# Relative-position attention on one Trainium2 core: bias bands and probabilities moved by halves of 64 rows

## The chip, the cores and the metric

The kernel runs on one NeuronCore of a Trainium2 chip. The metric is the device time of one launch in microseconds (us), the median of several runs. "Before" is the kernel as it stands, "after" the kernel with the change.

## The reference, cut to what matters

The model is one decoder layer over 8 batches of 512 tokens with 256 features: a self-attention with clipped relative positions, a linear cross-attention with an MLP, and a feed-forward with block quantization. The change touches the self-attention alone:

```python
MAX_REL = 20                                   # 16 heads of 16 features
idx = jnp.clip(pos[None, :] - pos[:, None], -MAX_REL, MAX_REL) + MAX_REL
rk2 = rel_k[idx]
rv2 = rel_v[idx]
attn1 = jnp.einsum('bhqd,bhkd->bhqk', q, k)
attn2 = jnp.einsum('bhqd,qkd->bhqk', q, rk2)
attn = jax.nn.softmax((attn1 + attn2) / scale, axis=-1)
w1 = jnp.einsum('bhqk,bhkd->bhqd', attn, v)
w2 = jnp.einsum('bhqk,qkd->bhqd', attn, rv2)
```

For a query at position p, the bias `attn2` takes 40 different values in a band of 40 keys around p, one constant value to the right of the band, and one constant to the left (which the kernel folds into the keys). In the same way `w2` needs the 40 probabilities of the band and two sums.

## The kernel before, in words

**Loops.** The program handles one batch after another. In a batch the self-attention works on four tiles t of 128 queries, each tile on four groups g of four heads (HG = 4, NG = 4): 16 groups a batch, 128 in all. The rest of the batch (cross-attention, MLP, quantized feed-forward, and the preparation of the next batch) follows and is TensorE work for the most part. The text calls the part from the first bias instruction to the last exponential of a batch the attention stage.

**The diagonal band.** The band lies along the diagonal, so each of the 128 partitions (queries) needs it at another column. The kernel shears it through DRAM: `store_band` (L510) writes the 128 x 40 band values of 16 heads, and `store_eb` (L587) the 128 values to the right of them (the constant, cut off by `tail_mask`), into rows of `bias_scr` that are SKEW = 169 elements long; `load_window` (L599) reads the same memory back in rows of WIN = 168 elements, which moves each row one column further. The window, 128 rows of 168 columns for 4 heads, lands in one half of `Wn`, between columns that hold zeros. The probabilities go the other way: `store_probs` (L676) writes a window of 168 columns for 4 heads in rows of 168, `load_band` (L682) reads 40 columns from rows of 169.

**One group.** TensorE makes the scores of a head (L1609). VectorE's custom instruction adds the bias from `Wn` and finds the row minimum (L1385, `bias`). ScalarE makes the exponentials into `P` (L1102, `exps`). TensorE transposes the probabilities (L1612); ScalarE (L1109) and for one head in four VectorE (L1392) copy the transposes out of PSUM; TensorE weighs the values a group later. GpSimd multiplies the probabilities by `mass_mask` (L876, `edge_mass`), VectorE sums them (L1398). GpSimd also makes the right edge of the bias for the next tile (L775, `far_edge`), into four slots of `Eb`.

**What sets the order.** Each engine's order is written out by hand. `Wn` and `P` have two halves, for even and odd groups. `exps` of group g + 2 waits until `store_probs` of group g has landed (`p_stored`) and until `edge_mass` of it is done (`mass_mul`); `bias` of group g + 2 waits for its window (`win_loaded`), and the window's load waits until the bias of group g is done. Nearly all DMAs go through one queue, SyncE's (SP in the profile), in its program order. `attn_tile` (listed below) gives that order for a group: load the window of group g + 2; load the next tile's queries of this group (`load_q`, L578) and store its right edge (`store_eb`); store this group's probabilities; load the band of group g - 1. The last waits until the probabilities of group g - 1 have landed, and what stands behind it on SP waits too. After the last group, `load_band(t, 3)` waits in this way for the store issued just before. `store_band` of tiles 2 and 3 is issued in tiles 0 and 1; those of tiles 0 and 1 go through ScalarE's queue (q10 in the profile) while the batch before is finished.

**Between two batches** GpSimd works at quantization steps (L469, L486), and between them at the first right edges, at the zero columns of `Wn` (`margins`, L811) and at the values (`values`, L823).

Of the kernel before, what the change touches and what calls it, by code (L numbers as in the profile page):

```python
# [21 lines left out]
NB, S, E, H, HD = 8, 512, 256, 16, 16  # L22
T = S // 128
# [11 lines left out]
SKEW = WIN + 1  # L35
# [14 lines left out]
HG = 4  # L50
NG = H // HG
GR = 88
# [25 lines left out]
EQ = HG * 128  # L78
# [12 lines left out]
def build(nc, bass, mybir, d, out):  # L91
# [5 lines left out]
    with ctx:  # L97
# [21 lines left out]
        tail_mask = sb("tail_mask", [128, 128])  # L119
# [71 lines left out]
        Eb = carve(4 * EQ, (4 * EQ,), ot_at).rearrange("p (k h c) -> p k h c", k=4, c=128)  # L191
# [102 lines left out]
        eb_stored = [sem(f"eb_stored{g}") for g in range(NG)]  # L294
# [28 lines left out]
        q_loaded = [sem(f"q_loaded{g}") for g in range(NG)]  # L323
# [4 lines left out]
        far_part = sem("far_part")  # L328
        win_loaded = [sem("win_loaded0"), sem("win_loaded1")]
# [182 lines left out]

        def eb_slot(t, g):

            return 2 + g % 2 if t else g
# [28 lines left out]
        def _(sp):  # L544
# [32 lines left out]
            def load_q(nb, t, g):  # L577
                sp.dma_start(Qp[:, g * HG:(g + 1) * HG, :],  # L578
                             q_scr[:, g * HG:(g + 1) * HG, t * 128:(t + 1) * 128]).then_inc(q_loaded[g], 16)
# [31 lines left out]
            def prepare(nb):  # L611
# [50 lines left out]
                for g in range(NG):  # L662
                    load_q(nb, 0, g)
                store_eb(nb, 0, 0)
                store_eb(nb, 0, 1)
# [4 lines left out]
            store_eb(0, 0, 2)  # L670
            store_eb(0, 0, 3)
            def batch(b, final):
                def store_probs(t, g):
                    sp.wait_ge(probs_ready, (b * T + t) * H + (g + 1) * HG + 1)
                    sp.sem_inc(waits_alone, 1)
                    sp.dma_start(prob_scr[t, g * HG:(g + 1) * HG, 0:128 * WIN].rearrange("h (p r) -> p h r", r=WIN),  # L676
                                 P[:, (g % 2) * HG:(g % 2 + 1) * HG, t * 128:t * 128 + WIN]).then_inc(p_stored[g % 2], 16)

                def load_band(t, g):
                    sp.wait_ge(p_stored[g % 2], 16 * ((b * T + t) * 2 + g // 2 + 1) + 1)  # L680
                    sp.sem_inc(waits_alone, 1)
                    sp.dma_start(Pband[:, t, g * HG:(g + 1) * HG, :],  # L682
                                 prob_scr[t, g * HG:(g + 1) * HG, :].rearrange("h (p r) -> p h r", r=SKEW)[:, :, 0:BAND]).then_inc(band_loaded[t], 16)

                def attn_tile(t, last):
                    for g in range(NG):
# [22 lines left out]
                sp.wait_ge(p_stored[1], 16 * T * 2 * (b + 1) + 1)  # L709
# [1399 lines left out]
```

## Time and profile before

| | us |
|---|---|
| median of 3 runs | 3040.7 (3030.44 to 3050.8) |
| the profiled execution, its own time | 3048.55 |
| its span from first to last instruction | 3046.8 |

One execution was profiled. The page gives busy time by engine, the time-line in 40 slices, the DMA queues, and the chain of work that ended last; further views split a chosen stretch. Batches repeat about every 365 us; the text looks at the fourth, whose attention stage lies between 1319 and 1406 us. A DMA packet here is one contiguous run of one row: a window or a store of 4 heads over 128 rows is 512 packets. The share of the 16 DMA engines can read slightly over 100%, since packets are counted where they start.

### The profile page before, as it was taken

To read this page: it belongs to the slowest core of one execution; us is meant where nothing else is said; L and a number is where in the kernel's file an instruction comes from. 1 tells how busy PE (TensorE), PEld (TensorE's weight loads), DVE (VectorE), ACT (ScalarE), POOL (GpSimd) and SP (SyncE) were. 2 spreads that over 40 slices of the span, in tenths; PEclk is the share of its full clock that TensorE was granted. 3 is DMA by queue.
4 is the path that set the end of the run, shared out by engine and by line. 5 is a ranking of instruction groups with operands and counts; after the bars stand their busy time and mean duration, and the time that the engine had idled before them with its cause. 6 is when DMAs were issued, how large, how long until landed. Compare 5 with 4: busy or idle time off the path is not lost.

```text
span 3046.8 us, 49455 instructions
## 1 busy us (share of the span) xinstructions
PE 2594.3 (85%) x14884; PEld 1778.5 (58%) x14884; DVE 1703.6 (56%) x3890; ACT 1167.8 (38%) x2089; POOL 1216.6 (40%) x977
## 2 busy tenths in 40 slices
PE   3688899878997889978999789987899788997867
PEld 1466567555665556656566455665566555665635
DVE  5736554666456664565646565466645566456635
ACT  1236333462234523354333542336323462234511
POOL 2543254433444245342544325443344433444221
PEclk8798899998999989998999989999899998999979
DMA  8508100880018700394005830069100870028500
GB/s 244 129 16 201 47 1 18 165 191 22 1 51 180 164 1 4 80 194 117 1 7 117 188 83 1 8 140 209 39 1 19 174 193 10 1 56 186 129 1 7
DMA packets 471337, 258.35 MB, mean 85 GB/s; under 512 B 211870, under 2 KB 467126, under 8 KB 468022
## 3 DMA queue, kind: packets, MB, share of 16 engines
q1 hardware_dynamic: 437990, 249.32, 34.8%
q10 hardware_dynamic: 33024, 5.24, 1.6%
q8 instruction: 139, 2.28, 0.3%
q14 instruction: 184, 1.51, 0.2%
HBM read 129.15 MB, written 125.35 MB: 84 GB/s over the span
## 4 chain that ended last, share of the span: by engine, by line
PE 57%; DMA 12%; SPq 8%; issue 8%; DVE 7%; ACT 4%; POOL 2%; ACTq 0%; DVEq 0%; POOLq 0%
PE PS L1609 52%; DMA prob_scr<-arena 9%; PE PS L1612 5%; SPq L578 2%; SPq L599 2%; DMA q_scr<-arena 2%; SPq L587 1%; DMA bias_scr<-arena 1%; ACT arena L1102 1%; SPq L682 1%; ACT arena L1109 1%; DVE arena L479 1%; POOL rstd L429 1%; SPq L510 1%; SPq L676 0%
## 5 line engine op out<-in xcount | busy, mean ns | idle before, releaser
L1609 PE MATMUL PS<-arena 128*17 128x128 f32 (+7 forms) x6656 | 755.0, 314 | 154.1 <-ACT arena L1102 140.8
L1609 PEld LDWEIGHTS PS<-arena 128*17 128x17 f32 (+2 forms) x6656 | 501.7, 125 | 344.4 <-ACT arena L1102 157.1
L1612 PE MATMUL PS<-ident,arena 128*128 128x128 f32 (+1 forms) x3312 | 542.8, 294 | 114.0 <-DVE arena L1306 35.1
L1612 PEld LDWEIGHTS PS<-ident,arena 128*128 128x128 f32 (+1 forms) x3312 | 408.1, 150 | 293.9 <-issue 114.5
L1385 DVE CUSTOM_DVE_ANT_0 PS<-PS,arena 128x512 f32<-128x512 f32 x512 | 347.1, 708 | 236.7 <-DMA arena<-bias_scr 132.5
L1609 PE MATMUL PS<-cwk,arena 128*128 128x512 f32 (+1 forms) x832 | 424.0, 635 | 2.5 <-ACT arena L995 2.5
L1102 ACT ACTIVATE arena<-PS,nmax 128x512 f32<-128x512 f32 x512 | 344.9, 702 | 208.3 <-DMA prob_scr<-arena 174.3
L429 POOL TENSOR_TENSOR crn<-crn,mhalf 128x8 f32<-128x8 f32 (+1 forms) x208 | 372.7, 1798 | 113.1 <-DVE crn L1294 111.6
L990 ACT ACTIVATE arena<-PS 128x512 f32<-128x512 f32 (+1 forms) x208 | 124.1, 597 | 611.1 <-PE PS L1609 611.1
L876 POOL TENSOR_TENSOR arena<-arena,mass_mask 128x512 f32<-128x512 f32 x128 | 163.8, 1280 | 389.4 <-ACT arena L1102 369.3
L1109 ACT ACTIVATE arena<-PS 128x512 f32<-128x512 f32 x384 | 237.7, 620 | 11.7 <-PE PS L1609 10.3
L1609 PEld LDWEIGHTS PS<-cwk,arena 128*128 128x128 f32 (+1 forms) x832 | 163.4, 201 | 133.4 <-issue 120.2
L429 POOL TENSOR_TENSOR rn<-rn,mhalf 128x16 f32<-128x16 f32 x32 | 92.9, 2904 | 287.5 <-DVE rn L1486 287.5
L429 POOL TENSOR_TENSOR crs<-crs,mhalf 128x1 f32<-128x1 f32 (+1 forms) x104 | 62.2, 598 | 322.7 <-DVE crs L1285 322.7
L1292 DVE TENSOR_REDUCE css<-arena 128x8 f32<-128x512 f32 (+1 forms) x208 | 141.7, 681 | 85.7 <-ACT arena L1000 85.5
L1313 DVE TENSOR_TENSOR arena<-arena,crn 128x512 f32<-128x512 f32 (+1 forms) x208 | 142.6, 686 | 64.5 <-POOL crn L429 63.0
L775 POOL TENSOR_TENSOR arena<-tail_mask,arena 128x512 f32<-128x512 f32 x128 | 133.4, 1048 | 108.8 <-DMA bias_scr<-arena 92.3
L429 POOL TENSOR_TENSOR rstd<-rstd,mhalf 128x4 f32<-128x4 f32 (+1 forms) x48 | 44.6, 929 | 254.8 <-DVE rstd L442 168.3
L1609 PE MATMUL PS<-cwq,arena 128*128 128x512 f32 x256 | 122.5, 623 | 14.4 <-DVE arena L1479 7.2
L1000 ACT ACTIVATE arena<-arena 128x512 f32<-128x512 f32 (+1 forms) x208 | 131.1, 630 | 3.5
L1609 PE MATMUL PS<-wdT,arena 128*128 128x256 f32 (+1 forms) x384 | 99.1, 401 | 33.9 <-ACT arena L1201 24.1
L1609 PE MATMUL PS<-arena,w 128*128 128x512 f32 x256 | 118.3, 608 | 7.2 <-DVE arena L1527 7.2
(161 smaller groups left out, 3572.7 us busy)
## 6 DMA issues: line engine op xcount, KB each, us to landing
arena<-bias_scr SPq DMA_DIRECT2D x128, 336.0 KB, 4.4
prob_scr<-arena SPq DMA_DIRECT2D x128, 336.0 KB, 5.1
bias_scr<-arena SPq DMA_DIRECT2D x128, 256.0 KB, 5.4
q_scr<-arena SPq DMA_DIRECT2D x128, 128.0 KB
arena<-q_scr SPq DMA_DIRECT2D x128, 128.0 KB, 5.7
arena<-k_scr SPq DMA_DIRECT2D x16, 768.0 KB, 11.5
arena<-prob_scr SPq DMA_DIRECT2D x128, 80.0 KB, 3.8
arena<-far_scr SPq DMA_DIRECT2D x16, 546.0 KB, 8.2
```

The lines of the kernel that those rows point to most:

```text
L429: pool.tensor_tensor(x, x, mhalf[0:x.shape[0], 0:x.shape[1]], ALU.pow).then_inc(done, 1)
L775: pool.tensor_tensor(Eb[:, eb_slot(t, g), :, :], tail_mask[:].unsqueeze(1).broadcast_to([128, HG, 128]), bcast(Rb[:, t, g * HG:(g + 1) * H ...
L876: pool.tensor_tensor(prod[:], P[:, (g % 2) * HG:(g % 2 + 1) * HG, t * 128 + BAND:t * 128 + BAND + 128], mass_mask[:].unsqueeze(1).broadcas ...
L990: act.activation(kns[0:n, j % 4, :], bank(6, parts=n), ACT.Copy).then_inc(kc_ready, 1)
L1000: act.activation(csq[0:crows(j % CT), j % 2, :], kns[0:crows(j % CT), j % 4, :], ACT.Square)\
L1102: act.activation(P[:, (g % 2) * HG + j, PAD:PAD + S], bank(j), ACT.Exp, bias=nmax[:, j:j + 1], scale=-1.0).then_inc(probs_ready, 1)
L1109: act.activation(PTs[:, pt_slot(t, h), :], bank(t_bank(t, h)), ACT.Copy).then_inc(pt_copied[0], 1)
L1292: st(dve.tensor_reduce(css[0:n, j % 2, :], csq[0:n, j % 2, :].rearrange("p (h c) -> p h c", c=XD), AX.X, ALU.add))
L1313: dve.tensor_tensor(k, k, bcast(crn[0:n, j % 2, :], XD), ALU.mult).then_inc(cs_ready, 1)
L1385: dve.tensor_tensor_reduce(out=bank(j), in0=bank(j), in1=Wz[:, at:at + S], scale=-0.25, scalar=BIG, op0=ALU.add, op1=ALU.min, accum_out=nm ...
L1609: return pe.matmul(o, l, r, start=start, stop=stop, **kw)
L1612: return pe.transpose(o, i, ident[0:i.shape[0], 0:i.shape[0]])
```

## The change: halves of 64 rows, pairs of groups, and a later band

Four things change together.

1. The shear is done for 64 rows at a time (HP = 64). A row of DRAM is now 105 elements long, and the window of a half has HWIN = 104 columns: 40 of the band and 64 to the right. `load_window` and `store_probs` issue two DMAs each, one for rows 0 to 63 and one for rows 64 to 127 whose columns lie 64 further. `tail_mask` and the slots of `Eb` shrink to 64 columns. The columns that a full window had beside the halves are filled on the core: zeros in rows 64 to 127 (a memset in `margins`), and for rows 0 to 63 the constant, by a new GpSimd copy for every group (`fill_far`, 64 rows of 4 x 64 elements). `fill_far` of group g + 2 comes behind `edge_mass` of group g; `bias` waits for it (`far_filled`).
2. Queries, right edges and bands are moved for eight heads (two groups) at a time: `load_q` and `store_eb` at odd groups, one DMA each where there were two.
3. Bands are loaded later: `load_band(t, 0)` at group 3 of the tile, `load_band(t, 1)` at group 1 of the next tile (at the end in the last tile).
4. `store_band` of tiles 2 and 3 moves to group 0 of tiles 1 and 2.

```diff
+HP = 64
+HWIN = HP + BAND
+SKEW = HWIN + 1
...
+        def half_rows(scr, t, g, i):
+
+            return scr[t, g * HG:(g + 1) * HG, i * HP * SKEW:i * HP * SKEW + HP * HWIN].rearrange("h (p r) -> p h r", r=HWIN)
...
-            def store_eb(nb, t, g):
-                sp.wait_ge(eb_ready, NG * (T * nb + t) + g + 2)
+            def store_eb(nb, t, k):
+                sp.wait_ge(eb_ready, NG * (T * nb + t) + 2 * (k + 1) + 1)
                 sp.sem_inc(waits_alone, 1)
-                sp.dma_start(bias_scr[t, g * HG:(g + 1) * HG].rearrange("h (p r) -> p h r", r=SKEW)[:, :, BAND:BAND + 128],
-                             Eb[:, eb_slot(t, g), :, :]).then_inc(eb_stored[g], 16)
+                at = eb_slot(t, 2 * k)
+                sp.dma_start(bias_scr[t, k * HP2:(k + 1) * HP2].rearrange("h (p r) -> p h r", r=SKEW)[:, :, BAND:HWIN],
+                             Eb[:, at:at + 2, :, :].rearrange("p k h c -> p (k h) c")).then_inc(eb_stored[k], 16)
...
-                sp.wait_ge(eb_stored[g], 16 * (T * nb + t + 1) + 1)
+                sp.wait_ge(eb_stored[g // 2], 16 * (T * nb + t + 1) + 1)
...
-                sp.dma_start(Wn[:, (g % 2) * HG:(g % 2 + 1) * HG, 0:WIN],
-                             bias_scr[t, g * HG:(g + 1) * HG, 0:128 * WIN]
-                             .rearrange("h (p r) -> p h r", r=WIN)).then_inc(win_loaded[g % 2], 16)
+                for i in range(2):
+                    sp.dma_start(Wn[i * HP:(i + 1) * HP, (g % 2) * HG:(g % 2 + 1) * HG, i * HP:i * HP + HWIN],
+                                 half_rows(bias_scr, t, g, i)).then_inc(win_loaded[g % 2], 16)
...
+                    for i in range(2):
+                        at = t * 128 + i * HP
+                        sp.dma_start(half_rows(prob_scr, t, g, i),
+                                     P[i * HP:(i + 1) * HP, (g % 2) * HG:(g % 2 + 1) * HG, at:at + HWIN]).then_inc(p_stored[g % 2], 16)
+
+                def load_band(t, k):
+                    for p in range(2):
+                        sp.wait_ge(p_stored[p], 32 * ((b * T + t) * 2 + k + 1) + 1)
+                        sp.sem_inc(waits_alone, 1)
+                    sp.dma_start(Pband[:, t, k * HP2:(k + 1) * HP2, :],
+                                 prob_scr[t, k * HP2:(k + 1) * HP2, :].rearrange("h (p r) -> p h r", r=SKEW)[:, :, 0:BAND]).then_inc(band_loaded[t], 16)
...
-                        if not last:
+                        if g % 2 and not last:
                             sp.wait_ge(scores_ready, (b * T + t) * H + (g + 1) * HG + 1)
                             sp.sem_inc(waits_alone, 1)
-                            load_q(b, t + 1, g)
-                            store_eb(b, t + 1, g)
+                            load_q(b, t + 1, g // 2)
+                            store_eb(b, t + 1, g // 2)
                         store_probs(t, g)
-                        if g:
-                            load_band(t, g - 1)
-                        if g == 1 and t < 2:
-                            store_band(sp, b, t + 2)
-                    load_band(t, NG - 1)
+                        if g == 0 and 1 <= t <= 2:
+                            store_band(sp, b, t + 1)
+                        if g == 1 and t:
+                            load_band(t - 1, 1)
+                        if g == 3:
+                            load_band(t, 0)
+                    if last:
+                        load_band(t, 1)
...
                 if t:
-                    pool.wait_ge(eb_stored[(g + 2) % NG], 16 * (T * nb + t + (1 if g >= 2 else 0)) + 1)
+                    pool.wait_ge(eb_stored[(g // 2 + 1) % NP], 16 * (T * nb + t + (1 if g >= 2 else 0)) + 1)
...
-            def margins(g):
+            def margins(nb, g):
...
+                pool.memset(Wn[HP:128, g * HG:(g + 1) * HG, 0:HP], 0.0).then_inc(margins_zero, 1)
...
+                fill_far(nb, 0, g)
+
+            def fill_far(nb, t, g):
+
+                m = (nb * T + t) * NG + g
+                if t or g > 1:
+                    pool.wait_ge(scores_biased, (m - 1) * HG + 1)
+                    pool.sem_inc(waits_alone, 1)
+                    pool.wait_ge(mass_mul, m)
+                    pool.sem_inc(waits_alone, 1)
+                pool.tensor_copy(Wn[0:HP, (g % 2) * HG:(g % 2 + 1) * HG, HWIN:WIN],
+                                 bcast(Rb[0:HP, t, g * HG:(g + 1) * HG, BAND], HP)).then_inc(far_filled, 1)
+                pool.wait_ge(far_filled, m + 2)
+                pool.sem_inc(waits_alone, 1)
...
                         edge_mass(t, g)
+                        if g + 2 < NG:
+                            fill_far(b, t, g + 2)
+                        elif t + 1 < T:
+                            fill_far(b, t + 1, g + 2 - NG)
...
+                        dve.wait_ge(far_filled, tile * NG + g + 2)
```

## Rows read from the trace of the kernel before

**Rows 1.** The page: spans, engines, and DMA share in 40 slices.
```profile
span 3046.8 us, 49455 instructions
PE 2594.3 (85%) x14884; PEld 1778.5 (58%) x14884; DVE 1703.6 (56%) x3890; ACT 1167.8 (38%) x2089; POOL 1216.6 (40%) x977
...
DMA  8508100880018700394005830069100870028500
```

**Rows 2.** Busy time by stretch: fourth attention stage's tiles 0 to 3, the rest.
```profile
core 0: us, PE busy (x) PEld busy (x) DVE busy (x) ACT busy (x) POOL busy (x), PEclk, DMA share, GB/s
1319.00:1343.00 24.00, 17.95 (x200) 13.11 (x197) 17.18 (x46) 14.65 (x26) 9.62 (x9) 0.93 0.92 174
1343.00:1368.00 25.00, 18.45 (x224) 13.42 (x224) 14.89 (x39) 16.43 (x30) 9.47 (x9) 0.93 1.00 209
1368.00:1388.00 20.00, 16.46 (x183) 11.85 (x183) 15.12 (x40) 15.94 (x30) 7.30 (x7) 0.91 0.96 223
1388.00:1411.00 23.00, 19.72 (x281) 13.77 (x280) 15.25 (x40) 18.93 (x35) 6.41 (x5) 1.00 0.59 155
1411.00:1684.00 273.00, 249.94 (x969) 169.95 (x969) 144.28 (x311) 79.86 (x141) 117.81 (x92) 0.94 0.20 47
```

**Rows 3.** Waits: who waited for what, total us, times, longest.
```profile
ACT arena L1102 <- DMA prob_scr<-arena: 174.3, 80, 6.0
...
PE PS L1609 <- ACT arena L1102: 140.8, 80, 5.4
...
DVE PS L1385 <- DMA arena<-bias_scr: 132.5, 53, 8.1
...
POOL arena L775 <- DMA bias_scr<-arena: 92.3, 46, 8.0
```

**Rows 4.** Time-line of ScalarE: first exponentials of tiles 0 to 3, last of all.
```profile
1320.21 1.34 ACT L1102 ACTIVATE arena<-PS,nmax 128x512 f32<-128x512 f32 x2 [2.76 <-DVE nmax L1385]
...
1343.41 1.26 ACT L1102 ACTIVATE arena<-PS,nmax 128x512 f32<-128x512 f32 x2 [4.64 <-DVE nmax L1385]
...
1368.28 1.26 ACT L1102 ACTIVATE arena<-PS,nmax 128x512 f32<-128x512 f32 x2 [4.08 <-DVE nmax L1385]
...
1388.41 1.26 ACT L1102 ACTIVATE arena<-PS,nmax 128x512 f32<-128x512 f32 x2
...
1391.09 0.71 ACT L1102 ACTIVATE arena<-PS,nmax 128x512 f32<-128x512 f32 x1
...
1405.22 0.77 ACT L1102 ACTIVATE arena<-PS,nmax 128x512 f32<-128x512 f32 x1
```

**Rows 5.** The chain of work that ended last, within tile 3 (start, us, what).
```profile
1388.09 5.20 DMA prob_scr<-arena
...
1393.37 0.36 SPq L682
...
1394.12 0.36 SPq L599
...
1394.99 3.74 DMA prob_scr<-arena
...
1398.83 0.70 ACT arena L1102
```

**Rows 6.** DMA queue (packets, MB, share of 16 engines) of 1368 to 1388.
```profile
q1 hardware_dynamic: 10036, 4.44, 95.9%
```

**Rows 7.** DMA: band stores on ScalarE's queue, whole run; DMA issues (KB, us to landing).
```profile
q10 hardware_dynamic: 33024, 5.24, 1.6%
...
bias_scr<-arena SPq DMA_DIRECT2D x128, 256.0 KB, 5.4
```

**Rows 8.** Busy time by stretch: loads of 128 rows at the start, of 48 rows later.
```profile
40.00:47.00 7.00, 3.63 (x8) 2.06 (x9) 5.85 (x11) 0.81 (x1) 3.34 (x2) 0.50 1.02 411
1297.00:1307.00 10.00, 7.26 (x34) 5.15 (x34) 6.98 (x9) 1.83 (x6) 6.14 (x7) 1.00 1.01 199
```

**Rows 9.** Time-line of GpSimd between the third and the fourth batch.
```profile
1296.38 2.06 POOL L775 TENSOR_TENSOR arena<-tail_mask,arena 128x512 f32<-128x512 f32 x2 [2.31 <-ACT arena L1064]
1298.39 1.38 POOL L486 TENSOR_TENSOR arena<-arena,qsc 128x704 f32<-128x704 f32 x1
...
1308.48 1.39 POOL L486 TENSOR_TENSOR arena<-arena,qsc 128x704 f32<-128x704 f32 x1 [0.27 <-DVE arena L481]
...
1313.51 0.40 POOL L823 COPY arena<-arena 128x256 f32<-128x256 f32 x1
```

**Rows 10.** Source lines: issue of the query load and the probability store on SP.
```profile
L578 SPq DMA_DIRECT2D arena<-q_scr x128: 359/508/12788, 107.2 to 2846.1; - x128
...
L676 SPq DMA_DIRECT2D prob_scr<-arena x128: 359/442/2276, 229.9 to 2865.4; - x128
```

More of the change, by code:

```diff
@@ L34 @@
 WP = WIN + NFAR
-SKEW = WIN + 1
+HP = 64
+HWIN = HP + BAND
+SKEW = HWIN + 1
 REGION = 128 * SKEW
@@ L51 @@
 NG = H // HG
+NP = NG // 2
+HP2 = 2 * HG
 GR = 88
@@ L77 @@
 LOADS = ((0, 1), (1, 4), (4, 8), (8, 12), (12, 13))
-EQ = HG * 128
+EQ = HG * HP
 SLOTS_AT = {("band", 0): (-6, -5), ("band", 1): (-4,), ("band", 2): (-3,), ("band", 3): (-2,),
@@ L118, in build @@
         ident = sb("ident", [128, 128])
-        tail_mask = sb("tail_mask", [128, 128])
+        tail_mask = sb("tail_mask", [128, HP])
         mass_mask = sb("mass_mask", [128, 128])
@@ L293, in build @@
         eb_ready = sem("eb_ready")
-        eb_stored = [sem(f"eb_stored{g}") for g in range(NG)]
+        eb_stored = [sem(f"eb_stored{k}") for k in range(NP)]
         xb_ready = sem("xb_ready")
@@ L322, in build @@
         k_loaded = sem("k_loaded")
-        q_loaded = [sem(f"q_loaded{g}") for g in range(NG)]
+        q_loaded = [sem(f"q_loaded{k}") for k in range(NP)]
         scores_ready = sem("scores_ready")
@@ L328, in build @@
         far_part = sem("far_part")
+        far_filled = sem("far_filled")
         win_loaded = [sem("win_loaded0"), sem("win_loaded1")]
@@ L661, in prepare @@
                     sp.dma_start(Kp[lo * HD:hi * HD, :, :], k_scr[0:(hi - lo) * HD]).then_inc(k_loaded, 16)
-                for g in range(NG):
-                    load_q(nb, 0, g)
+                for k in range(NP):
+                    load_q(nb, 0, k)
                 store_eb(nb, 0, 0)
-                store_eb(nb, 0, 1)
             prepare(0)
@@ L669, in _ @@
             first_window(0, 1, quant_c)
-            store_eb(0, 0, 2)
-            store_eb(0, 0, 3)
+            store_eb(0, 0, 1)
             def batch(b, final):
@@ L728, in batch @@
                     first_window(b + 1, 1, quant_c)
-                    store_eb(b + 1, 0, 2)
-                    store_eb(b + 1, 0, 3)
+                    store_eb(b + 1, 0, 1)
                 store_out(3)
@@ L738, in _ @@
             for k in range(2):
-                sp.wait_ge(win_loaded[k], 16 * T * 2 * NB + 1)
-            for g in range(NG):
+                sp.wait_ge(win_loaded[k], 32 * T * 2 * NB + 1)
+            for g in range(NP):
                 sp.wait_ge(q_loaded[g], 16 * T * NB + 1)
@@ L857, in _ @@
             pool.wait_ge(m_act, 4 + 1)
-            margins(0)
-            margins(1)
+            margins(0, 0)
+            margins(0, 1)
             pads(0)
@@ L957, in batch @@
                     pool.sem_inc(waits_alone, 1)
-                    margins(0)
+                    margins(b + 1, 0)
                 finish(3)
                 if not final:
-                    margins(1)
+                    margins(b + 1, 1)
                     far_edge(b + 1, 0, 2)
@@ L1097, in exps @@
                         act.wait_ge(mass_mul, m)
-                        act.wait_ge(p_stored[g % 2], 16 * (tile * 2 + g // 2) + 1)
+                        act.wait_ge(p_stored[g % 2], 32 * (tile * 2 + g // 2) + 1)
                     if t == 0 and h == 0:
@@ L1128, in empty @@
                     if t >= 2:
-                        act.wait_ge(eb_stored[t], 16 * T * (b + 1) + 1)
+                        act.wait_ge(eb_stored[t - 2], 16 * T * (b + 1) + 1)
                     if not last:
@@ L1380, in bias @@
                     if j == 0:
-                        dve.wait_ge(win_loaded[g % 2], 16 * (tile * 2 + g // 2 + 1) + 1)
+                        dve.wait_ge(win_loaded[g % 2], 32 * (tile * 2 + g // 2 + 1) + 1)
+                        dve.wait_ge(far_filled, tile * NG + g + 2)
                     dve.wait_ge(scores_ready, u + 2)
@@ L1409, in attn_dve @@
                             edge_sum(t, h // HG)
-                dve.wait_ge(margins_zero, 3 * (b + 1) + 1)
+                dve.wait_ge(margins_zero, 5 * (b + 1) + 1)
                 dve.sem_inc(waits_alone, 1)
@@ L2081, in _arrange @@
     d["ident"] = np.eye(128, dtype=f)
-    d["tail_mask"] = (np.arange(128)[None] < 128 - p).astype(f)
+    d["tail_mask"] = (np.arange(HP)[None] < HP - p % HP).astype(f)
     c = np.arange(128)[None] + MAX_REL
```

29 lines of the change are left out of this document (13 added, 16 removed).

## The prediction, on record before the changed kernel ran

> **What bounds the kernel now.** I read the page first: PE is busy for 85% of the span, yet the DMA digits swing between 0 and 8, once for each batch [rows 1]. So the kernel alternates between a stage that the DMA fills and a long one of TensorE. The view by stretch shows it for the fourth batch [rows 2]. In tiles 0, 1 and 2 of the attention stage the 16 DMA engines are busy for 92%, 100% and 96% of the time while no other engine passes 83%; in tile 3, which loads no queries and stores no right edges, the share is 59% and PE is at 86%. In the 273 us that follow, PE is 92% busy and the DMA 20%: there the change can gain nothing. The waits agree: ScalarE waits 174.3 us for stores of probabilities, VectorE 132.5 us for windows, and TensorE 140.8 us for exponentials, which is the first wait passed on [rows 3].
>
> The time-line gives the tiles' lengths, from first exponential to first exponential: 23.2, 24.9 and 20.1 us, and 17.6 us for tile 3 until the last one ends (1405.22 + 0.77) [rows 4]. The stage is **85.8 us**, eight times 686 us of the 3048.6.
>
> **The DMA time, part by part.** A group moves five times 512 packets: window and probabilities of 672 B, right edge 512 B, queries 256 B, band 160 B, 454 B on average. After the change they are 416, 416, 256, 256 and 160 B, 301 B on average: a third fewer bytes, but exactly as many packets. What a packet costs must be worked out. Tile 2 holds no band store: 10036 packets, 4.44 MB, 95.9% of 16 engines for 20 us, thus 30.6 ns for 442 B [rows 6]. With large packets the engines reach 411 GB/s [rows 8], 16/411 = 0.039 ns for a byte; that leaves 30.6 - 17.2 = 13.4 ns that doesn't depend on size. A mean packet then costs 31.1 ns before and 13.4 + 0.039 x 301 = 25.1 ns after, a ratio of **0.81**. The bounds: 0.66 if time goes with bytes, 1.0 if with packets. I take 0.81, since it rests on the two rows nearest to either end.
>
> A band store is 2048 packets of 160 B; on ScalarE's queue they took 1.6% x 16 x 3046.8 us / 33024 = 23.6 ns each [rows 7], so 3.0 us of DMA a tile. It leaves tile 0, stays in tile 1 and comes to tile 2. DMA time of the tiles now, share times length [rows 2]: 22.1, 25, 19.2 and 13.6 us. After: (22.1 - 3.0) x 0.81 = 15.5; (25 - 3.0) x 0.81 + 3.0 = 20.8; 19.2 x 0.81 + 3.0 = 18.6; tile 3 about 11.
>
> **What the halves cost in ports.** The port question speaks against these numbers. While the keys are loaded, in slices of 48 rows, the DMA engines are 101% busy but move 199 GB/s, half of the 411 that loads of 128 rows reach [rows 8]. At 199 GB/s over 16 engines a packet of 416 B takes at least 33 ns, as much as 672 B took at full rate (13.4 + 26.2 = 40 ns) but for a sixth, instead of the 29.6 ns of my sum. The Trainium skill, "SBUF — State Buffer", section on the DMA port swizzle, states why: rows 0 to 63 reach 8 of 16 ports, and two transfers for the two halves serialize. By that rule the kernel's half windows would run at half rate; the trace agrees for its slices of 48 rows. I give it a case of its own below.
>
> **Issue and order on SP.** An issue takes 0.36 to 0.5 us [rows 10]. A tile has 16 half windows and half stores, 2 query loads, 2 edge stores, 2 band loads: 22 for 20, one issue (0.4 us) later for the second half of windows and stores, on a queue that is no longer full. The late bands remove a wait: in tile 3 SP stands at the band load until a store lands at 1393.3, so the probabilities of group 0, ready at 1391.8 [rows 4], are stored at 1395.0, and ScalarE waits for them until 1398.8 [rows 5]. Worth up to 3 us at a tile's start where the DMA isn't the bound; I count 1.8 in tile 3. The waits of the new band loads are for stores at least one group old, except at the very end, where it waits as before.
>
> Against this, an odd group now queues 1024 query and 1024 edge packets (256 B, 23.4 ns) ahead of its probabilities: 3.0 us, where 512 x (23.4 + 33.4)/16 = 1.8 us stood. Twice a tile, 1.2 us, less the shorter window in front (0.3): **+1.7 us** in tiles 0 and 2. In tile 1 the DMA sets the length anyway.
>
> **GpSimd.** `far_edge` halves from 1.03 to 0.5 us [rows 9]; `fill_far` costs 0.4, the price of the copy of as many elements a row [rows 9], and each sits in idle time: GpSimd is busy for 9.6 of 24 us [rows 2]. If that cover went, `fill_far` would delay the window's use: it ends about 2 us after the exponentials of group g, against 4 us until group g + 2 is due. Between batches two more memsets and fills come before or behind the last quantization step, which follows VectorE by 0.27 us: +0.8 us. The edge pair ahead of an earlier step (2.06 us, that step right behind it) shrinks by 1.0 us. Net nothing.
>
> **The engines' floor.** Without waits for DMA a tile takes what tile 3 takes, 17.6 us less the hole on SP: about 16 to 16.8 (PE is busy for 16.5 in tile 2 [rows 2]). So tile 0: 16.8 + 1.7 = 18.5; tile 1: 20.8 at 99% of DMA, 21.0; tile 2: 18.6 at 96%, 19.3; tile 3: 17.6 - 1.8 = 15.8. **Sum 74.6 for 85.8 us; 11.2 us, times 8 is 90 us.** 3048.6 - 90 = 2959 for an execution like the profiled one. The median shown is 7.9 us lower; between the two I say **2955 us**. TensorE's clock, granted at 0.91 to 0.93 in the stalled tiles and 1.00 (all at 2.4 GHz) in tile 3 [rows 2], can only add; left out.
>
> **Rivals.**
> A. *Halves move no faster than full windows did* (ports, above). Only the edge packets shrink, by 256 x 0.039 = 10 ns x 512/16 = 0.32 us a group. Tiles: 18.5, 25 - 1.3 = 23.7, 19.2 - 1.3 + 3.0 = 20.9, 16: 79.1, saved 6.7 x 8 = 54 us, **2990**. For: the 199 GB/s. Against: packets this small may be held by their fixed share, not by the port.
>
> B. *The packet count alone sets the time.* Tile 0 19.1, tile 1 25, tile 2 22.2, tile 3 16: 82.3, saved 28 us, **3015 to 3025**. For: a 160 B store packet took 23.6 ns, far over 13.4 + 6.2 [rows 7]; small writes are dear, and the edge becomes one. The Trainium skill, "DMA: Bandwidth & Descriptors", Specifications, says that transfers under 512 B are read, modified and written; it would apply to every packet of the changed stage. The trace shows it at most for the 160 B stores.
>
> C. *Slower: the pair of right edges comes too late.* The second pair of the next tile is stored at group 3, and `load_window(t + 1, 2)` needs it at group 0, one group (4.2 us) later, where it had two; an edge store lands after 5.4 us (median) now with half the packets [rows 7]. SP then stands there, and the probabilities of group 0 with it. The first pair, stored at group 1, is what `far_edge(t + 1, 2)` waits for on GpSimd, in front of `edge_mass(t, 2)` and `fill_far(t + 1, 0)`. GpSimd already waits 92.3 us for this [rows 3]. It decides once landing takes over about 6 us. With B's packets and two stalls of 2 us in each of three tiles: 23.1 + 29 + 26.2 + 16 = 94.3, **+68 us, 3110**. Against: each landing is in a queue that the case itself must keep full.
>
> D. *The DMA drops out as a bound* (ratio near 0.66): 17.5, 17.8, 17.5, 15.5 = 68.3, saved 140 us, **2905**.
>
> **How the numbers follow.** Chances: my forecast 0.42, A 0.21, B 0.18, C 0.12, D 0.07. The range takes in D to B and leaves most of C out: **2895 to 3048**. About 1% (30 us) is what a measurement of this kernel can tell from no change. Faster by over 1%: forecast, A, D and a fifth of B, 0.74. Within 1%: most of B, 0.15. Slower: C less its mild part, 0.11.
>
> **What would show it.** In the changed profile tiles 0 and 2 should have a DMA share of 80 to 95% and tile 1 above 95%; each packet some 25 ns; ScalarE's wait for probabilities and VectorE's for windows together should fall from 307 to under 200 us. Rival A shows as a mean packet of 28 to 30 ns; B as 31 ns; C as GpSimd's wait for `bias_scr` above 150 us and windows of group 2 issued over 2 us after the bias of group 0 ended. The stretch after the attention stage should stay at 273 us; if it doesn't, the step between batches is wrong. I am wrong altogether if tile 1 stays at 25 us with a DMA share near 1.

## The result, and the profile after

The changed kernel is **slower by 0.9%**: 3064.0 us median against 3038.8 us for the kernel before in the same set of runs (10 executions each), ratio 1.0089 with a 95% interval of 1.0068 to 1.011. The forecast was 2955 us in a range up to 3048. The median of the kernel before lay between 3025 and 3063 us from one set of runs to the next, so from here on each time is given as a ratio to the kernel before of its own set. The sets are: this pair; e1 to e4; e5 to e8; e9 to e12; e13 to e16, the last four each on a chip of its own. Two runs of one set compare directly. Two ratios of different sets compare only if a chip slows both kernels alike, which no run tested; such a difference is called "across sets" below, and its size is not firm.

The page of the changed kernel: span, TensorE, the DMA share in 40 slices, the bytes and the main queue (packets, MB, share of 16 engines).

```profile
span 3060.4 us, 50131 instructions
...
PE 2579.8 (84%) x14884; PEld 1778.9 (58%) x14884; DVE 1704.5 (56%) x3890; ACT 1171.1 (38%) x2089; POOL 1218.7 (40%) x1121
...
DMA  8507200671017700375005720067100770028500
...
q1 hardware_dynamic: 439014, 196.86, 32.1%
```

The queue carries as many packets as before (437,990) with 196.86 MB where there were 249.32, and every engine has the same work. The stages' digits are lower than in [rows 1], and the stages are no shorter. Busy time by stretch of the fourth batch, tiles 0 to 3, then the rest, then the stage as a whole (the columns of [rows 2]):

```profile
1326.00:1345.00 19.00, 15.54 (x160) 11.59 (x161) 14.43 (x39) 14.58 (x26) 7.46 (x10) 0.93 0.54 115
1345.00:1371.00 26.00, 18.04 (x227) 13.70 (x225) 15.63 (x41) 16.45 (x31) 9.16 (x13) 0.89 0.85 133
1371.00:1398.00 27.00, 18.71 (x224) 13.69 (x223) 15.78 (x41) 16.43 (x31) 9.08 (x13) 0.88 0.88 128
1398.00:1418.00 20.00, 17.73 (x230) 12.75 (x232) 15.41 (x41) 16.39 (x31) 6.46 (x8) 0.94 0.60 120
1418.00:1692.00 274.00, 249.52 (x1043) 169.87 (x1031) 146.12 (x317) 82.26 (x146) 118.67 (x97) 0.96 0.20 45
1326.00:1418.00 92.00, 70.02 (x833) 51.73 (x837) 61.25 (x159) 63.85 (x116) 32.16 (x42) 0.91 0.74 125
```

Tile 0 is 5 us shorter, tile 1 a little longer, tile 2 longer by 6 to 7 us, tile 3 by 1 to 2, and the stretch behind the stage is what it was (274 us for 273). From the starts of the exponentials in all eight batches the mean lengths are 23.8, 25.6, 20.4, 17.9 before and 19.0, 26.3, 26.6, 19.0 after (the sum is 3 us a batch, 25 of the 3040). Over tiles 1 and 2 as a whole no engine is the bound: TensorE is busy for 69%, the DMA engines for 85 and 88% with 133 and 128 GB/s, where the kernel before moved 209 and 223. (A part of each tile is different; see below.) The waits (total us, times, longest) say who stands:

```profile
POOL arena L788 <- DMA bias_scr<-arena: 303.2, 48, 9.4
...
ACT arena L1138 <- DMA prob_scr<-arena: 174.9, 47, 7.7
PE PS L1646 <- ACT arena L1138: 172.5, 59, 7.0
...
DVE PS L1422 <- DMA arena<-bias_scr: 141.3, 76, 4.9
```

ScalarE and VectorE together wait 316 us where they waited 307 [rows 3]; GpSimd's wait for stored edges (L788 is `far_edge`) grew from 92 to 303. SP's issues show why, at the same place of three kernels: the start of tile 1 in the fourth batch. A row is the start, the time of the issues in it with gaps between them, the line, and what moves; "x2" merges two. First the kernel before. L682 loads a band, L599 a window, L578 queries; L587 stores an edge, L676 probabilities:

```profile
1341.56 1.61 SPq L676 DMA_DIRECT2D prob_scr<-arena  x1
1343.39 4.52 SPq L682 DMA_DIRECT2D arena<-prob_scr  x2
1348.26 0.36 SPq L599 DMA_DIRECT2D arena<-bias_scr  x1
1349.17 0.36 SPq L578 DMA_DIRECT2D arena<-q_scr  x1
1349.76 0.36 SPq L587 DMA_DIRECT2D bias_scr<-arena  x1
1350.23 0.44 SPq L676 DMA_DIRECT2D prob_scr<-arena  x1
```

The second band load waits until the probabilities stored at 1341.56 have landed, at 1347.47. The window of group 2 could have been asked for when the bias of group 0 ended, at 1343.29; it goes out 5 us later, and the probabilities of group 0, ready at 1346.80, go out at 1350.23. Now the changed kernel. L610 is a window (two halves), L587 queries, L597 an edge pair, L686 probabilities (two halves), L693 a band load, L515 a band store:

```profile
1344.05 1.25 SPq L610 DMA_DIRECT2D arena<-bias_scr  x2
1345.48 0.47 SPq L587 DMA_DIRECT2D arena<-q_scr  x1
1346.13 0.45 SPq L597 DMA_DIRECT2D bias_scr<-arena  x1
1346.70 2.38 SPq L686 DMA_DIRECT2D prob_scr<-arena  x2
1349.38 0.37 SPq L693 DMA_DIRECT2D arena<-prob_scr  x1
1352.17 1.26 SPq L610 DMA_DIRECT2D arena<-bias_scr  x2
1353.61 1.25 SPq L686 DMA_DIRECT2D prob_scr<-arena  x2
1355.07 0.43 SPq L515 DMA_DIRECT2D bias_scr<-arena  x1
1355.86 1.76 SPq L610 DMA_DIRECT2D arena<-bias_scr  x2
1357.80 0.47 SPq L587 DMA_DIRECT2D arena<-q_scr  x1
1358.49 1.39 SPq L597 DMA_DIRECT2D bias_scr<-arena  x1
1360.09 3.74 SPq L686 DMA_DIRECT2D prob_scr<-arena  x2
1364.12 0.37 SPq L693 DMA_DIRECT2D arena<-prob_scr  x1
1366.80 1.26 SPq L610 DMA_DIRECT2D arena<-bias_scr  x2
```

The wait for the band is gone, and another stands in its place. The edge pair issued at 1346.13 lands at 1352.00; the window of group 2 needs it and is issued at 1352.17, although the bias of group 0 had ended at 1348.15. The probabilities of group 0, ready at 1349.24, stand behind it until 1353.61. Two groups later it happens again, and harder: the band store of 2048 packets (L515) goes ahead of the window, the queries and the next pair; that pair lands 8.2 us after its issue, and the next window goes out right behind it, at 1366.80. Tile 2 repeats both.

The two holds are not of one kind. Behind the band store the DMA queue itself is full. The main queue from 1356.8 to 1362.5 (packets, MB, share):

```profile
q1 hardware_dynamic: 2614, 0.60, 130.0%
```

In this stretch the first half of the probabilities takes SP 3.08 us to issue (at 1360.09, in the chain below), where the median of a half is about 0.6. So here the transfers themselves hold the tile for some 6 us, although its mean share is 0.85. The chain of waits of this stretch passes through the edge stores (start, us, what):

```profile
1346.13 5.87 DMA bias_scr<-arena
...
1360.09 3.08 SPq L686
1363.22 3.86 DMA prob_scr<-arena
1367.24 0.70 ACT arena L1138
...
1371.92 6.19 DMA bias_scr<-arena
```

Over the whole run edge and band stores hold 9% of the chain that ended last, where they held 1%; stores of probabilities fell from 9% to 2%.

### The profile page after: what moved, and what is told of

Its sections match the earlier page's. It is cut to its first block, busy times and chain, and to the rows that moved or that the text cites. A ratio compares the mean times of both kernels' runs of the same rounds, so it can differ in the third digit from the quotient of the medians.

```text
span 3060.4 us, 50131 instructions
## 1 busy us (share of the span) xinstructions
PE 2579.8 (84%) x14884; PEld 1778.9 (58%) x14884; DVE 1704.5 (56%) x3890; ACT 1171.1 (38%) x2089; POOL 1218.7 (40%) x1121
## 3 DMA queue, kind: packets, MB, share of 16 engines
q1 hardware_dynamic: 439014, 196.86, 32.1%
## 4 chain that ended last, share of the span: by engine, by line
PE 58%; DMA 12%; SPq 9%; DVE 8%; issue 6%; ACT 4%; POOL 2%; ACTq 0%; DVEq 0%; POOLq 0%
PE PS L1646 53%; DMA bias_scr<-arena 9%; PE PS L1649 5%; SPq L610 4%; SPq L686 2%; DMA prob_scr<-arena 2%; SPq L587 1%; DVE arena L484 1%; ACT arena L1138 1%; ACT arena L1145 1%; DMA q_scr<-arena 1%; POOL rstd L434 1%; SPq L597 0%; DVE qrc L458 0%; DVE arena L1349 0%
## 5 line engine op out<-in xcount | busy, mean ns | idle before, releaser
L788 POOL TENSOR_TENSOR arena<-tail_mask,arena 128x256 f32<-128x256 f32 x128 | 78.9, 622 | 334.0 <-DMA bias_scr<-arena 303.2
L1435 DVE TENSOR_REDUCE mass<-arena 128x4 f32<-128x512 f32 x128 | 87.4, 683 | 89.8 <-POOL arena L908 89.8
```

## Experiments

The edits are given against the changed kernel, or against the kernel before where that is said. Ratios are to the kernel before, with 95% intervals.

### The four parts, one at a time

**e1**: the kernel before with part 1 (halves, `fill_far`) alone.

> The kernel before with part 1 alone: half windows and half stores of 104 columns, fill_far, edges of 64 columns; queries, edges and bands per group, bands and band stores issued where the kernel before issues them. Theory 1 (the halves are good by themselves, pairing spoils them): the DMA share of the tiles falls to some 75 to 85% and the kernel is faster than before, 2980 to 3010 us. Theory 2 (the halves themselves cost: 0.6 us for each half issue on SP instead of 0.36, half of the ports): 3035 to 3080 us, no faster than before.

Measured: **0.9995 (0.998 to 1.0009)**. Fifty megabytes less move, and the time does not change. Its main queue, for the 249.32 MB of the kernel before:

```profile
q1 hardware_dynamic: 442086, 196.87, 32.4%
```

**e2**: edges stored and waited for group by group again. **e3**: the band store back at group 1. **e4**: both.

```diff
 # e2
-                            store_eb(b, t + 1, g // 2)
+                        if not last:
+                            store_eb(b, t + 1, g)
...
-                sp.wait_ge(eb_stored[g // 2], 16 * (T * nb + t + 1) + 1)
+                sp.wait_ge(eb_stored[g], 16 * (T * nb + t + 1) + 1)
 # e3
-                        if g == 0 and 1 <= t <= 2:
-                            store_band(sp, b, t + 1)
...
+                        if g == 1 and t < 2:
+                            store_band(sp, b, t + 2)
```

> The changed kernel with the right edges stored group by group again, as soon as each is made; all else as changed. Theory 1 (the pair of edges comes too late and holds GpSimd and SP): GpSimd's wait for bias_scr falls from 303 us to under 120, tiles 1 and 2 shorten by 3 us each, about 3000 to 3020 us. Rival (the band store ahead of an odd group is the cause): the wait falls, but the kernel stays within 10 us of the changed one, 3055 to 3070.

> The changed kernel with the band stores of tiles 2 and 3 issued at group 1 of tiles 0 and 1 again (part 4 undone), all else as changed. Rival (band store is the cause): the 10 and 11 us groups of tiles 1 and 2 shorten to about 7, tile 0 gets longer by less; 3020 to 3040 us. Theory 1: the pair still gates; within 12 us of the changed kernel, 3052 to 3070, with time moved from tile 2 to tile 0.

> The changed kernel with both undone: edges group by group, band stores at group 1 of tiles 0 and 1. If the two effects are separate, its gain over the changed kernel is the sum of the two runs before it; if both act through the same wait, it is close to the better of the two. Theory 1 expects 2990 to 3010 us, faster than before; theory 2 (halves cost) expects 3035 or more.

Measured: e2 **0.9812 (0.9785 to 0.9839)**, e3 **0.9971 (0.9957 to 0.9986)**, e4 **0.984 (0.9809 to 0.9871)**. Without the pair of edges the change is a gain: e2 is 1.9% below the kernel before. What the pair costs is less firm. With the band store back it is 1.2% within one set (e3 against e4, 3053.5 and 3017.9 us). With the moved band store it is 2.8% across sets (1.0089 against 0.9812, some 84 us); by the plain medians, 3064.0 and 3008.7 us, it would be 1.8%. In e2 GpSimd's wait for stored edges (`far_edge` is L791 there) falls from 303 to 108 us, as expected:

```profile
POOL arena L791 <- DMA bias_scr<-arena: 107.6, 30, 7.8
```

The moved band store costs 1.2% with pairs in place, across sets (a pair of one set follows with e13 and e14), and nothing without them (e2 against e4, within the intervals). The two act together: a store that lands late is made later by what is put ahead of it.

The tiles show what the band store itself is worth. Mean lengths over the eight batches are 24.4, 25.5, 20.4 and 19.3 us in e3, against 19.0, 26.3, 26.6 and 19.0 in the changed kernel: the store that leaves tile 0 takes 5.4 us with it and costs tile 2 6.2 us (across sets; e13 and e14 repeat it within one).

**e6**: the kernel before with part 3 (late bands, two groups at once) alone.

```diff
 # against the kernel before
                         store_probs(t, g)
-                        if g:
-                            load_band(t, g - 1)
+                        if g == 1 and t:
+                            load_band(t - 1, 1)
                         if g == 1 and t < 2:
                             store_band(sp, b, t + 2)
-                    load_band(t, NG - 1)
+                        if g == 3:
+                            load_band(t, 0)
+                    if last:
+                        load_band(t, 1)
```

> The kernel before with part 3 alone: bands in two loads of eight heads, half a tile behind; whole windows, queries and edges per group. Theory (the old band loads hold SP while a store lands): 1 to 2% faster than before, most of it in tiles 0, 1 and 3. Rival (queries in pairs gave e4 its gain over e1): within 0.4% of before.

Measured: **0.9837 (0.9818 to 0.9856)**, 49 us. This run shows that the transfers alone did not set the length of the stage before. Its main queue, on its page:

```profile
q1 hardware_dynamic: 436966, 249.31, 35.0%
```

Its fourth stage by stretch, tiles 0 to 3 (columns of [rows 2]):

```profile
1293.00:1314.00 21.00, 16.51 (x170) 13.29 (x174) 15.43 (x42) 14.67 (x26) 8.07 (x7) 0.84 0.89 184
1314.00:1337.00 23.00, 18.28 (x256) 13.18 (x246) 16.43 (x43) 16.63 (x31) 10.25 (x10) 1.00 1.08 233
1337.00:1355.00 18.00, 16.50 (x209) 12.50 (x214) 14.73 (x39) 15.85 (x30) 7.34 (x8) 0.91 1.02 255
1355.00:1371.00 16.00, 14.86 (x194) 10.78 (x189) 13.85 (x36) 15.88 (x30) 4.67 (x4) 1.00 0.66 171
```

And its waits:

```profile
ACT arena L1108 <- DMA prob_scr<-arena: 90.4, 56, 5.8
...
DVE PS L1391 <- DMA arena<-bias_scr: 71.0, 28, 8.0
```

The same bytes in 1024 fewer of 438,000 packets go through a stage that is 8 us shorter in the mean (80.4 for 88.7 us, counted from the first bias instruction; these two traces are of different sets, and the 49 us of the medians within the set are 6 us a stage). Tile 1 moves 233 GB/s with a share of 1.08, where I had read 209 and 1.00 as its limit, tile 2 255 for 223. The waits of ScalarE and VectorE fall from 307 to 161 us. At the place shown above SP now does this (L601 window, L685 band load, L678 probabilities):

```profile
1312.61 0.58 SPq L678 DMA_DIRECT2D prob_scr<-arena  x1
1313.49 0.81 SPq L685 DMA_DIRECT2D arena<-prob_scr  x1
1316.18 0.36 SPq L601 DMA_DIRECT2D arena<-bias_scr  x1
...
1318.73 0.44 SPq L678 DMA_DIRECT2D prob_scr<-arena  x1
```

The bias of group 0 ended at 1315.88 and the window follows 0.3 us later, where 5.0 us passed before and 4.0 in the changed kernel.

### What the halves are worth

**e7** is e2 without the halves: whole windows, query pairs, late bands, band store at group 0. **e8** has halves and late bands, with queries and edges by group and the band store at group 1; it is e6 with halves.

> The kernel of e2 without the halves: whole windows of 168 columns, edges of 128 columns per group, queries in pairs, bands late, band stores at group 0 of tiles 1 and 2. If the halves gain what a fifth less DMA time should, this is slower than e2 by 1 to 2%, a ratio of 0.99 to 1.00. If what the halves save is spent on SP, it is as fast as e2, 0.975 to 0.985.

> The kernel of e4 with queries group by group again: halves, edges per group, late bands, band stores at group 1 of tiles 0 and 1. Between e1 (0.9995) and e4 (0.984). Late bands the cause of the step: 0.984 to 0.989. Query pairs the cause: 0.995 to 1.0.

Measured: e7 **0.9865 (0.9839 to 0.9891)**, e8 **0.9863 (0.9844 to 0.9882)**. Halves give 0.5% between e7 and e2 and cost 0.3% between e6 and e8; the intervals touch in the one case and overlap in the other. The first of these is across sets, the second and e1 within one. In all three settings the halves are worth about nothing, though 52 MB of 249 go away. The result of e7 fell between its two stated cases.

**e5** and **e16** ask what the splitting itself costs. In both, each window and each store of probabilities of the kernel before becomes two DMAs, with the bytes unchanged: in e5 of 64 rows and four heads, in e16 of 128 rows and two heads.

```diff
 # e5, against the kernel before; the stores of probabilities likewise
+                for i in range(2):
+                    sp.dma_start(Wn[i * 64:(i + 1) * 64, (g % 2) * HG:(g % 2 + 1) * HG, 0:WIN],
+                                 bias_scr[t, g * HG:(g + 1) * HG, i * 64 * WIN:(i + 1) * 64 * WIN]
...
 # e16
+                for i in range(2):
+                    sp.dma_start(Wn[:, (g % 2) * HG + 2 * i:(g % 2) * HG + 2 * i + 2, 0:WIN],
+                                 bias_scr[t, g * HG + 2 * i:g * HG + 2 * i + 2, 0:128 * WIN]
...
```

> The kernel before, with each window load and each probability store issued as two DMAs of 64 rows by 168 columns: same bytes, same packets, nothing else. Theory 2 (a half costs 0.65 us of SP against 0.5 us for a whole, and reaches half of the ports): 1.5 to 4% slower than before, with the issues at 0.6 us each and landings later. Rival (the halves cost nothing, edges and fill_far took the gain of run e1): within 0.5% of before.

> The kernel before, with each window load and probability store issued as two DMAs of two heads by 128 rows: packets, bytes and number of issues as in e5 (1.0143), but all 128 rows in each. If the second issue on SP is the cost: 1.010 to 1.016. If half of the ports is: 1.000 to 1.005. The length of one issue (0.61 us in e5, 0.36 for whole windows) tells whether the shape or the count makes it long.

Measured: e5 **1.0143 (1.0124 to 1.0163)**, e16 **1.0016 (0.9999 to 1.0033)**. A second issue and a second landing cost nearly nothing; cutting at row 64 costs 1.4%. (e5 is just under the 1.5 to 4% of its theory, and well clear of the rival.) The issue of the windows by source line (minimum, median, maximum ns), e5:

```profile
L600 SPq DMA_DIRECT2D arena<-bias_scr x256: 574/610/1897, 220.8 to 2880.8; - x128
```

and e16:

```profile
L600 SPq DMA_DIRECT2D arena<-bias_scr x256: 359/462/2728, 221.4 to 2863.0; - x128
```

By the medians, a DMA of 64 rows takes SP 0.61 us to issue, one of 128 rows with two heads 0.46, and a whole window of the kernel before 0.36: two half windows hold SP for 1.2 us where a whole one took 0.36.

The Trainium skill, "SBUF — State Buffer", says in "Door 1: The DMA port swizzle" that rows 0 to 63 reach only 8 of the 16 ports, and in "Can I just issue two DMAs to hit both halves?" that two DMAs for the two halves serialize. The difference of e5 and e16 has the sign that this would give. The landings speak on both sides: the fastest window lands after 3.0 us in e5 and 2.4 in e16, but the medians are 3.6 and 3.5. The longer issue and the ports come with the same cut, and no run here separates them.

e5 also puts e1 in another light. e1 has the cut at row 64 and fewer bytes, e5 the cut alone: 0.9995 against 1.0143. So the smaller transfers are worth some 1.5% (across sets, and with `fill_far` in the balance), and the cut takes it back. The bytes did count for something in the stage before; the halves were no way to get at it.

### Where the pair of edges hurts

**e9**: e6 with edge pairs. It asks whether pairs cost without halves too.

> The kernel of e6 (whole windows, late bands, ratio 0.9837) with the right edges of 128 columns stored for two groups at a time, as the changed kernel does. Theory 1 (the pair of edges is what spoils the change, whatever the size of the windows): 2 to 3% slower than e6, a ratio of 1.003 to 1.015, GpSimd's wait for bias_scr from 58 us to over 200. Rival (it hurts only together with halves or the moved band store): 0.98 to 0.99.

Measured: **0.9942 (0.9922 to 0.9963)**, 1.1% above e6 (across sets) and between the two stated cases; GpSimd's wait for edge stores rises from 58 to 285 us. Pairs cost with whole windows as well.

**e10**: four edge slots for two, so that `far_edge` waits for a store a whole tile old; SP's order stays.

```diff
-            return 2 + g % 2 if t else g
+            return g
...
-                    pool.wait_ge(eb_stored[(g // 2 + 1) % NP], 16 * (T * nb + t + (1 if g >= 2 else 0)) + 1)
+                    pool.wait_ge(eb_stored[g // 2], 16 * (T * nb + t) + 1)
```

> The changed kernel with the edges of every tile in four slots by group (two pairs of slots) instead of one pair of slots for tiles 1 to 3, so far_edge waits for a store a whole tile old; the pairs are stored as in the changed kernel. Splits theory 1 in two: if GpSimd standing before edge_mass is the cost, 0.98 to 0.99 of before; if SP standing at the window's load is, 1.0 to 1.01, with GpSimd's wait gone and the windows of group 2 still issued when the pair lands.

Measured: **1.0132 (1.0099 to 1.0165)**. GpSimd's wait for stores is gone, and nothing is gained; the others wait longer:

```profile
DVE PS L1422 <- DMA arena<-bias_scr: 220.3, 70, 5.2
ACT arena L1138 <- DMA prob_scr<-arena: 219.9, 56, 8.2
```

So the 303 us on GpSimd were idle time that cost nothing. The hold that is left is SP's, at `load_window`. Why e10 is even 0.4% above the changed kernel (across sets), outside both cases of its expectation, stays open.

**e13**: e10 with both edges of a pair made at even groups and stored there, behind the probabilities; the queries stay at groups 1 and 3. **e14**: e13 with the band store back at group 1.

```diff
 # e13, against e10
                             load_q(b, t + 1, g // 2)
-                            store_eb(b, t + 1, g // 2)
                         store_probs(t, g)
+                        if g % 2 == 0 and not last:
+                            store_eb(b, t + 1, g // 2)
...
-                        if t + 1 < T:
+                        if t + 1 < T and g % 2 == 0:
                             far_edge(b, t + 1, g)
+                            far_edge(b, t + 1, g + 1)
```

> The kernel of e10 (changed kernel with four edge slots) with both edges of a pair made at groups 0 and 2 and stored there, behind the probabilities: one group earlier than in the changed kernel, and apart from the query pair at groups 1 and 3. Theory (the pair comes one group too late for SP's window load): 0.975 to 0.985 of before, 3% under e10, windows of group 2 issued as soon as the bias of group 0 is done. Rival (the cost is in the size of the small writes, wherever they stand): 1.00 to 1.01.

> The kernel of e13 with the band stores at group 1 of tiles 0 and 1. In e4 against e2 that order cost 0.3%; here the store would stand behind the query pair, so 0 to 0.5% slower than e13; if the band store at group 0 now delays edges, up to 0.5% faster.

Measured: e13 **0.9923 (0.9897 to 0.9948)**, 2.1% below e10 across sets, where 3% was expected; e14 **0.9804 (0.979 to 0.9818)**, 1.3% below e13 within the set, where at most 0.5% was expected, and 2.8% below the changed kernel across sets. The pair need not be given up: storing it one group earlier (and behind the probabilities, which e13 changes with it) buys back most of what e2 gives, and the rest comes with the band store. The tiles repeat what e3 showed: 18.2, 24.8, 25.4 and 17.6 us in e13, 24.2, 23.0, 18.6 and 17.6 in e14. Tile 0 is 6 us longer for the band store that it gets back, tiles 1 and 2 shorter by 1.8 and 6.8. e14 beats both kernels; e2 (0.9812) lies within its interval and e6 (0.9837) close to it.

**e15**: the changed kernel with queries by group. It asks whether the burst of queries and edges in odd groups was to blame.

> The changed kernel with queries loaded group by group. Theory (the pair of edges is late on its own): within 0.5% of the changed kernel, 1.004 to 1.012 of before. Rival (the burst of queries and edges in one group is the cost): 0.99 to 1.00.

Measured: **1.015 (1.0131 to 1.017)**, above both expected ranges and 0.6% above the changed kernel (across sets). ScalarE waits 253 us for stores of probabilities, for 175. The query pairs are not the cause of the loss; why the kernel is slower without them was not followed up.

### Two that gained nothing

**e11**: e8 with four edge slots. **e12**: e11 with the probabilities stored ahead of queries and edges.

> The kernel of e8 (halves, all per group, late bands; 0.9863) with the four edge slots by group, which the smaller edges leave room for. GpSimd waits 58.8 us for bias_scr in e8; without it 0.2 to 0.8% faster than e8, a ratio of 0.978 to 0.984. If SP's issues bound it: 0.985 to 0.988.

> The kernel of e11 with store_probs issued ahead of load_q and store_eb in every group. Theory (SP's half issues of 0.6 us delay the probabilities, for which ScalarE waits 111.8 us in e8): 0.5 to 1% faster than e11. Rival (edges and queries then come late instead, as the pairs did): slower than e11 by as much.

Measured: e11 **0.9878 (0.9835 to 0.9922)**, e12 **0.9882 (0.985 to 0.9913)**; e8 had 0.9863. Neither gain came. In e12 ScalarE's wait for probabilities falls from 119 to 56 us and VectorE's for windows rises from 138 to 178: SP has one order, and what is served earlier makes another late.

## Why the prediction was wrong

Point by point.

- **The bound: the step that failed.** I took a DMA share of 92 to 100% [rows 2] for the limit of tiles 0 to 2 and let their time follow the DMA's work. The work fell nearly as I said: share times length of the fourth stage is 0.74 x 92 = 68 us, against 65.9 in my sum (15.5 + 20.8 + 18.6 + 11), where the tiles of before gave 80. The time did not follow: the stage is 3 us longer (90.8 for 87.7 in the mean) and not 11 shorter. What I had at nothing is the wait of SP, in its program order, for one landing, behind which the next window and the next probabilities stand. e6 takes such a wait out at equal bytes and gains 1.6%; the edge pair puts one in, and e2 without it is a gain of 1.9%. I had noted the hold for tile 3 [rows 5] and did not carry it to tile 1, where it is as well (4.52 us at L682, above), at a share of 1.00. The DMA was not without weight: e1 against e5 gives the smaller transfers some 1.5%, and behind the band stores the queue is full.
- **Late bands.** The mechanism was right, the term mis-sized and misplaced: 1.8 us in tile 3 alone, 14 us in all. Alone they bring 49 us, from all four tiles (2.0, 3.2, 1.3 and 1.8 us by the means of the two traces, which are of different sets and so add up to 66 us instead of 49).
- **Halves.** In the fourth stage a packet of the main queue took 0.731 x 16 x 92 us / 39,574 = 27.2 ns, against 0.858 x 16 x 92 us / 41,355 = 30.5 before: a ratio of 0.89, where I had 25 ns and 0.81. That size is not what failed: e1 saves 52 MB and no time. I priced the split at one issue of 0.4 us; it is two of 0.61 for one of 0.36, and e5 puts the cut at row 64 at 1.4% of the run.
- **The band store.** At 23.6 ns a packet [rows 7] I gave it 3.0 us wherever it stands; the tiles of e3 and of e13 and e14 give 5.4 to 6.8 us in tiles 0 and 2. In the changed tile 1 it is issued at 1355.07, with only the probabilities of group 0 (landed by 1356.69) and the end of a window ahead of it, and lands at 1363.00, 7.9 us later, and the window behind it takes until 1363.72. Moving it takes about as much from tile 0 as it gives to tile 2; the net loss of 1.2% (1.3% within the set of e13 and e14) comes from its place ahead of the window and the pair.
- **Tiles.** Tile 0 came out at 19.0 against 18.5, but by luck: the halves alone made it 3.0 us longer (26.8 in e1, for 23.8, across sets), and the band store that left took 5.4 us and not 3.0. Tile 1 stayed at 26 with a share of 0.85, a case that my sign ("25 us with a share near 1") did not foresee: one part of it waits for the pair, another runs with a full queue behind the band store. Tile 2 took 26.6 for 19.3, tile 3 19.0 for 15.8: the pair that tile 2 stores at group 1 lets the window (3, 0) out at 1393.73, and tile 3 starts with its windows late. The stretch behind the stage stayed at 274, as forecast, so the step between batches was right. Of the other signs, the share of tile 2 (0.88) came as stated; those of tile 0 (0.54 for at least 0.80) and tile 1 (0.85 for over 0.95) did not, and ScalarE and VectorE together wait 316 us and not under 200.
- **The odd-group burst**, +1.7 us in tiles 0 and 2: not borne out for the queries. e15 takes their half of it away, and tile 0 grows from 19.0 to 22.4 us. The length of tile 0 in the changed kernel does not test it.
- **GpSimd, net nothing:** right. `fill_far` takes 0.39 us, `far_edge` 0.62 (I had 0.5), and e10 shows that even 303 us of waiting there cost nothing.
- **Rivals.** A (halves move no faster) and B (packets alone) describe the DMA work and fall with the bound, though A's doubt about a cut at row 64 is what e5 bears out. C was the right one in kind: the pair lands at a median of 6.0 us (5.4 before), the point from which I said it decides, and SP stands at `load_window(t + 1, 2)`. It also stands at `load_window(t + 1, 0)` for the pair of group 1, which I had not listed. I gave it 0.12 and 3110 us because I believed that a queue must stay full for it; it needs only one landing (5.9 us at 1346.13) that is longer than a group (4.2 us), and it came with a tile share of 0.85. Of its two signs GpSimd's wait (over 150 us) came true at 303 us and costs nothing, and the other did not discriminate, since the window of group 2 was 5.0 us late in the kernel before too. Its tiles summed to 94.3 us, and 90.8 were measured. I took C's loss against a base in which late bands were worth little; the kernel without the pair (e2) is 57 us under the kernel before, so a loss of some 84 us (across sets) shows as 25.

One account fits roughly: late bands −1.6%, the pair +2.8% (1.2 of them the moved band store's), halves and the rest about nothing, which makes +1.2% where 0.9% was measured. The 2.8% join two sets. Within sets the pair alone costs 1.2% (e3 against e4), late bands bring 1.6% (e6), and the band store ahead of the late window costs 1.3% (e13 against e14). The directions are shown, the sizes only to some tenths of a per cent.

## What to carry to other kernels

A DMA share near 100% does not by itself show that transfers bound a stage; first read the issuing queue in order and ask at each wait what stands behind it. Joining two transfers in one makes the first complete a group later: compare the landing time under load with the groups that are left until its reader, and put no long store between a late store and its reader. A saving of bytes that needs a cut across the rows must be priced with the issue time of the pieces.

## What the runs showed of the hardware

- A DMA of 64 rows takes 0.61 us to issue on SP (median), of 128 rows with half the heads 0.46, of 128 rows with four heads 0.36; cut at row 64, the same bytes in the same packets cost 1.4% of the run, cut between heads 0.2%.
- The busy share of the DMA engines is no ceiling at 1.00: e6 has 1.08 over 23 us, and 11% more bandwidth than a stretch of the kernel before at 1.00.
- 2048 packets of 160 B, stored with little ahead of them, take 7.9 us from issue to landing; 4140 packets of the main queue start in that time, so what is issued behind them runs beside them. It lands later than without them (window halves after 6.7 to 6.8 us; their median is 2.7).
- With such a queue an issue on SP can itself be held: 3.08 us for a half store (at 1360.09) whose usual length is about 0.6.

```profile
arena<-bias_scr SPq DMA_DIRECT2D x256, 104.0 KB, 2.7
...
bias_scr<-arena SPq DMA_DIRECT2D x64, 256.0 KB, 6.0
```

These two rows are of the changed kernel's DMA issues (KB each, median us from issue to landing). Whether the packets of the band store are slow or only in the way of the others was not separated.
